# Eight transformer layers on eight cores: other PSUM banks for the attention stages, no warm-up matmuls at one layer end

## The edit

The scores of steps 3, 4 and 5 move to other banks, and so do the turned probabilities of most steps and the weighed values of steps 0 and 1; the waits of scores, turn and weigh follow the new owners. The maxima of steps 2 and 3 are taken in two instructions instead of one, with the reciprocals of step 1 between them. In layer 0 the weights of step 2 of the schedule (the second half of Wv) are rounded, and their low part taken, one double step later. The matmuls on the identity at the end of layer 6 (16 and 4 calls of matmul) are gone; the ones before layer 0 stay.

```diff
-ROUND_FIRST = [(1, 2), (3,), (4, 5), (6, 7), (8, 9, 10), (11,)]
+ROUND_FIRST = [(1,), (2, 3), (4, 5), (6, 7), (8, 9, 10), (11,)]
...
-        score_tiles = [psS[0], psS[1], psTM, psTM, psS[1], psS[1], psS[0], psS[0]]
-        score_at = [0, 0, 0, GT, 0, GT, 0, GT]
+        score_tiles = [psS[0], psS[1], psTM, psS[0], psTM, psTM, psS[0], psS[0]]
+        score_at = [0, 0, 0, 0, 0, GT, 0, GT]
...   turned_bank
-            return psS[1 if s in (4, 5) else 0][:, s % 2, :]
+            return psS[0 if s in (6, 7) else 1][:, s % 2, :]
+        def weighed_two(n):
+            return psT if n else psS[0][:, 0, :]
...   weighed_bank
-            return psS[1][:, 0, 0:GT] if s == PAIRS - 1 else psT[:, s % 2 * GT:(s % 2 + 1) * GT]
+            return psS[1][:, 0, 0:GT] if s == PAIRS - 1 else weighed_two(s // 2)[:, s % 2 * GT:(s % 2 + 1) * GT]
...   round_two on ScalarE and low_two on VectorE: psT becomes weighed_two(n)
...   attention on VectorE
+                maxima(ph, 2)
                 reciprocals(ph, 1)
-                maxima_of_two(ph, 2)
+                maxima(ph, 3)
...   scores on TensorE
-                if s == 4:
-                    pe.wait_ge(exp_done, quad(ph, 1) + 1)
+                if s in (3, 4):
+                    pe.wait_ge(exp_done, quad(ph, 0 if s == 3 else 2) + 1)
                 if s == 6:
-                    pe.wait_ge(pt_ready, quad(ph, 3) + 1)
+                    pe.wait_ge(o_lo, o_use(ph, 1) + 1)
...   turn
-                if KIND[ph] != L1 and s in (4, 6):
+                if KIND[ph] != L1 and s in (0, 6):
                     pe.wait_ge(*normed(ph, s + 1))
...   weigh
-                if s == 0:
-                    pe.wait_ge(exp_done, quad(ph, 3) + 1)
-                if s in (2, 4, 6):
+                if s in (0, 2):
+                    pe.wait_ge(exp_done, quad(ph, s + 3) + 1)
+                if s in (4, 6):
                     pe.wait_ge(o_lo, o_use(ph, s - 1) + 1)
...   layer_end on TensorE
-                    if not PLACES[ph][3]:
-                        warm(psT, WARM)
                     turn_x(ph + 1)
-                    if not PLACES[ph][3]:
-                        warm(psT, WARM // 4)
```

More of the change, by code:

```diff
@@ L611, in round_two @@
                 act.wait_ge(pv_full, o_use(ph, n + 1) + 1)
-                act.activation(OH[:, n:n + 2, :], psT.rearrange("p (s n) -> p s n", s=2), ACT.Copy).then_inc(o_hi, 2)
+                act.activation(OH[:, n:n + 2, :], weighed_two(n).rearrange("p (s n) -> p s n", s=2), ACT.Copy).then_inc(o_hi, 2)
             def round_o(ph, n):
@@ L840, in maxima @@
                     heads = score_tiles[s][:, :, 0:GT].rearrange("p e (b n) -> p e b n", b=B)
-                    to = negmax[:, 0:8].rearrange("p (e q b) -> p e q b", e=2, q=2)[:, :, s, :]
+                    at = s // 2 % 2 * 8
+                    to = negmax[:, at:at + 8].rearrange("p (e q b) -> p e q b", e=2, q=2)[:, :, s % 2, :]
                 dve.reduce_max(to, heads, AX_X, negate=True).then_inc(max_ready, 1)
@@ L882, in low_two @@
                 dve.wait_ge(o_hi, o_use(ph, n + 1) + 1)
-                dve.tensor_tensor(OL[:, n:n + 2, :], psT.rearrange("p (s n) -> p s n", s=2), OH[:, n:n + 2, :].bitcast(F32),
-                                  ALU.subtract).then_inc(o_lo, 2)
+                dve.tensor_tensor(OL[:, n:n + 2, :], weighed_two(n).rearrange("p (s n) -> p s n", s=2),
+                                  OH[:, n:n + 2, :].bitcast(F32), ALU.subtract).then_inc(o_lo, 2)
             def low_o(ph, n):
```

## The program it belongs to

```python
def attention(x, ctx, Wq, Wk, Wv, Wo, bo):          # h = layernorm(x) goes in as x
    q = (x @ Wq).reshape(b, n, HEADS, D_HEAD)
    k = (ctx @ Wk).reshape(b, m, HEADS, D_HEAD)
    v = (ctx @ Wv).reshape(b, m, HEADS, D_HEAD)
    sim = jnp.einsum('bihd,bjhd->bhij', q, k) * SCALE
    attn = jax.nn.softmax(sim, axis=-1)
    out = jnp.einsum('bhij,bjhd->bihd', attn, v).reshape(b, n, HEADS * D_HEAD)
    return out @ Wo + bo
...
u, gate = jnp.split(h @ Wp + bp, 2, axis=-1)
x = (u * jax.nn.gelu(gate, approximate=False)) @ W2 + b2 + x
```

## Baseline

| | before |
|---|---|
| device time, median of 3 (lowest to highest) | 310.98 us (309.46 to 311.6) |
| the profiled execution: its own time, its span on the slowest core | 310.23 us, 308.4 us |
| spans of the eight cores | 305.2 to 308.4 us |
| TensorE busy | 289.1 us (94%) |
| VectorE, ScalarE, GpSimd busy | 57%, 64%, 67% |
| chain that ended last | PE 65%, DVE 15%, ACT 10%, DMA 5%, POOL 3%, issue 2% |
| instructions | 6484 |

### One profiled run, no edit

How to read it: one execution, slowest core, us unless ns; L and a number is a source line. 1 busy time by engine, 2 the same in 40 slices (tenths; PEclk the granted TensorE clock), 3 DMA queues, 4 the chain that set the end, 5 groups by cost and what they waited for, 6 DMA issues and landing times.

```text
span 308.4 us, 6484 instructions; the slowest of 8 cores (305.2 to 308.4 us)
## 1 busy us (share of the span) xinstructions
PE 289.1 (94%) x2464; PEld 265.7 (86%) x2464; DVE 176.8 (57%) x454; ACT 197.4 (64%) x559; POOL 206.4 (67%) x119
## 2 busy tenths in 40 slices
PE   6997899997999999999999997999998999799995
PEld 5996789896999998999999786988987878699995
DVE  4763553767627343166545966766465576666533
ACT  2667775469975974855563569946785646992331
POOL 2488479355993998698884056998798835698000
PEclk9998999999999999999999999999999999999999
DMA  6999537940367377667446020357442640000000
GB/s 166 201 266 261 150 70 216 226 124 0 86 193 202 104 171 236 177 131 211 139 136 199 7 68 2 108 173 203 134 138 68 194 148 2 2 2 0 2 0 34
DMA packets 28318, 38.19 MB, mean 124 GB/s; under 512 B 2560, under 2 KB 17920, under 8 KB 28160
## 3 DMA queue, kind: packets, MB, share of 16 engines
q1 hardware_dynamic: 28144, 37.77, 44.1%
q10 hardware_dynamic: 144, 0.02, 0.0%
HBM read 37.52 MB, written 0.26 MB: 122 GB/s over the span
## 4 chain that ended last, share of the span: by engine, by line
PE 65%; DVE 15%; ACT 10%; DMA 5%; POOL 3%; issue 2%; DVEq 0%; ACTq 0%
ACT Pr L605 8%; PE psG L1057 8%; PE psG L1058 7%; PE psG L1059 7%; PE psTM L1223 6%; PE psTM L1057 6%; PE psTM L1058 5%; PE psTM L1059 5%; DMA raw<-in_L_xattn_a_Wv 4%; PE psS L1191 3%; PE psS L1208 3%; PE psS L1330 2%; POOL WL L512 2%; DVE PT L870 2%; DVE negmax L849 2%
## 5 line engine op out<-in xcount | busy, mean ns | idle before, releaser
L512 POOL TENSOR_TENSOR WL<-raw,WH 128x1024 fp32r<-128x1024 f32 x65 | 154.0, 2394 | 45.2 <-ACT WH L580 45.1
L580 ACT ACTIVATE WH<-raw 128x1024 fp32r<-128x1024 f32 x66 | 68.6, 1068 | 5.7 <-DMA raw<-in_L_xattn_a_Wv 5.7
L519 POOL TENSOR_TENSOR Pr<-Pr,rsum 128x512 f32<-128x512 f32 x39 | 41.5, 1067 | 26.2 <-DVE rsum L858 25.6
L1057 PE MATMUL psG<-hTh,WH 128*128 128x256 f32 x192 | 56.9, 296 | 0.0
L605 ACT ACTIVATE Pr<-psS,negmax 128x128 f32<-128x128 f32 x136 | 47.7, 379 | 11.1 <-DVE negmax L842 11.0
L1058 PE MATMUL psG<-hTl,WH 128*128 128x256 f32 x192 | 54.5, 284 | 0.0
L1059 PE MATMUL psG<-hTh,WL 128*128 128x256 f32 x192 | 54.4, 283 | 0.0
L1057 PE MATMUL psTM<-WH,OH 128*128 128x256 f32 x144 | 42.9, 298 | 0.0
L874 DVE TENSOR_SCALAR QK<-psG 128x512 f32<-128x512 f32 (+1 forms) x48 | 26.4, 556 | 26.0 <-PE psG L1059 24.2
L1058 PE MATMUL psTM<-WL,OH 128*128 128x256 f32 x144 | 40.6, 282 | 0.0
L1059 PE MATMUL psTM<-WH,OL 128*128 128x256 f32 x144 | 40.6, 282 | 0.0
(11 more groups left out here) (120 smaller groups left out, 597.3 us busy)
## 6 DMA issues: line engine op xcount, KB each, us to landing
raw<-in_L_xattn_Wq SPq DMA_DIRECT2D x10, 512.0 KB, 4.7
raw<-in_L_xattn_Wo SPq DMA_DIRECT2D x10, 512.0 KB, 4.3
raw<-in_L_xattn_a_Wo SPq DMA_DIRECT2D x4, 512.0 KB, 11.5
raw<-in_L_xattn_Wk SPq DMA_DIRECT2D x8, 256.0 KB, 4.9
raw<-in_L_xattn_Wk SPq DMA_DIRECT2D x16, 128.0 KB, 5.4
raw<-in_L_xattn_ff_Wp SPq DMA_DIRECT2D x8, 256.0 KB, 3.7
raw<-in_L_xattn_Wv SPq DMA_DIRECT2D x8, 256.0 KB, 3.4
raw<-in_L_xattn_Wv SPq DMA_DIRECT2D x16, 128.0 KB, 4.0
```

Of the source, the lines that this page charges most:

```text
L512: pool.tensor_tensor(WL[:, i % SLOTS, part], raw[:, i % RAWS, part], WH[:, i % SLOTS, part].bitcast(F32), ALU.subtract).then_inc(lo_done[" ...
L519: pool.tensor_tensor(p4, p4, rsum[:, s % RING, :].unsqueeze(2).to_broadcast([P, 4, P]), ALU.mult).then_inc(p_ready, 1)
L580: act.activation(WH[:, i % SLOTS, :], raw[:, i % RAWS, :], ACT.Copy).then_inc(hi_done, 1)
L1057: pe.matmul(ps, lh, rh, start=start, stop=False, skip_group_check=True)
```

## Forecast, written ahead of the run

TensorE, busy for 94% of the span, was taken to bound the kernel. 311.0 us less gains of 8.1 (3.6 + 3.6 + 0.9), plus 1.9 for clock and 1.1 for later loads, gave 305.9 us; range 302.5 to 309.5 us.

## On the chip

The edit saved 1.5% of the run time.

| | before | after |
|---|---|---|
| device time, median (lowest to highest) | 311.22 us (309.46 to 311.6) | 305.97 us (305.68 to 306.81) |
| ratio, 95% interval | | 0.9847 [0.9804, 0.9889] |
| profiled execution: own time, span on the slowest core | 310.23 us, 308.4 us (core 7) | 306.81 us, 305.0 us (core 4) |
| spans of the eight cores | 305.2 to 308.4 us | 301.9 to 305.0 us |

The page of the kernel after, slowest core: busy time by engine, granted clock in 40 slices, and the chain that ended last.

The account below looks back on a forecast made before the run.

Parts of the forecast that it names:

- The scores of step 6 no longer wait for the copies out of their bank.: Five sixteen-head attention layers: new banks remove TensorE's wait for the copies emptying that bank, 5.2 us in five waits.
- The exponentials of step 2 start as soon as step 2's own maxima are there.: Attention layers: split maxima close ScalarE's 1.37 us gap, shortening the first weighing's wait (3.1 us in three).
- GpSimd gives part of the gain back at the turns of steps 4 and 5, so a cross layer gains 1.2 us and the self layer 0.9 us.: Later attention layers: GpSimd's normalising and low parts hold those turns; 1.2 us for each of three cross layers, 0.9 us second self.
- The joint wait at the turn of step 0: Turn 0 waits for steps 0 and 1; part of the strongest opposing case, 312.5 us; chance of slower 0.08.
- Layer 0 gains 3.6 us, less 1.1 us for later loads.: Layer 0: exponentials before Wv rounding earn 2.1 us (gap) and 1.5 us (clock); 1.1 us allowed for later low parts, loads.
- Taking out the warming matmuls earns nothing and costs 1.9 us of clock, in the turn and the first 3 us of the last layer.: End of layer 6: the turn of x waits for Z anyway; the longer idle stretch halves the clock, losing 1.9 us.
- the sum of 305.9 us: Whole kernel: forecast time, from 311.0 us less 8.1 us of gains, plus 1.9 us clock loss and 1.1 us allowance.

## Looking back

### Why the time was right, and which step was not

The main cause of the gain is the new assignment of PSUM banks together with the maxima of steps 2 and 3 taken one by one. With the banks, their waits and the split maxima alone, on the kernel before, the layers 1, 4, 5 and 6 took 36.41, 32.48, 42.75 and 32.43 us, against 37.48, 33.55, 43.74 and 33.51 us before: 4.2 us, the whole gain of these layers. How much the split maxima would give on the old banks was not tried. What remains of the 5.25 us is a gain in layer 0 less a loss of 1.2 to 2.4 us in the last layer.

*The scores of step 6 no longer wait for the copies out of their bank.* Right: 5.2 us of waits in five attention layers went. What it is worth differs by layer, which I had not seen. With this wait alone put back, the second self layer (layer 5, attention to x itself) went from 42.75 to 43.79 us, all of its gain, but the cross layers 4 and 6 (attention to the context) grew by 0.3 us only.

*The exponentials of step 2 start as soon as step 2's own maxima are there.* Right: ScalarE's gap of 1.37 us before them is gone. Layer 6 of the changed kernel, core 4:

```profile
254.62 0.24 ACT L609 ACTIVATION_READ_ACCUMULATOR Pr<-psS,negmax 128x1 f32 x1
254.80 0.37 ACT L609 ACTIVATE Pr<-psTM,negmax 128x128 f32<-128x128 f32 x1
```

In the cross layers this is the larger part: with the maxima of steps 2 and 3 released together again, layer 4 went from 32.49 to 33.36 us, while the second self layer stayed at 42.73 us.

*GpSimd gives part of the gain back at the turns of steps 4 and 5, so a cross layer gains 1.2 us and the self layer 0.9 us.* The sizes were close (1.06 to 1.09 and 0.99 us); the place was wrong, and this is the step that failed. Layer 6 on core 7, TensorE's first projection, scores of step 6 and turns of steps 4 and 6, before and then after:

```profile
253.88 0.34 PE L1085 MATMUL psG<-hTh,WH 128*128 128x256 f32 x1
...
269.15 1.16 PE L1191 MATMUL psS<-KC,QK 64*128 64x128 f32 x16 [1.11 <-DVE PT L870]
...
271.26 1.09 PE L1208 MATMUL psS<-ident,Pr 128*128 128x128 f32 x8
...
276.39 1.04 PE L1208 MATMUL psS<-ident,Pr 128*128 128x128 f32 x8
```

```profile
247.02 0.34 PE L1091 MATMUL psG<-hTh,WH 128*128 128x256 f32 x1
...
260.26 1.16 PE L1197 MATMUL psS<-KC,QK 64*128 64x128 f32 x16
...
262.48 1.09 PE L1214 MATMUL psS<-ident,Pr 128*128 128x128 f32 x8
...
268.39 1.09 PE L1214 MATMUL psS<-ident,Pr 128*128 128x128 f32 x8 [0.18 <-POOL Pr L523]
```

Counted from the layer's start, the scores of step 6 come 2.0 us earlier than before and the turn of step 4 still 1.9 us (15.46 against 17.38 us); the turn of step 6 only 1.1 us (21.37 against 22.51 us). There GpSimd's list puts two low parts of weight blocks, 4.73 us, ahead of the normalising that this turn waits for. With the normalising ahead of the second of them the turn came 0.34 us earlier, and layers 4 and 6 took 32.10 and 32.04 us instead of 32.49 and 32.42 us. So GpSimd's list takes 0.34 us of the 0.8 us that the lead loses between the two turns. The other 0.4 us go at the weighings of steps 4 and 5, where TensorE's weight loads (PEld) wait for VectorE's copies. These stand behind a low part that waits 1.03 us for ScalarE, which does a weight rounding first. Layer 6 of the changed kernel, core 7:

```profile
262.10 1.10 ACT L584 ACTIVATE WH<-raw 128x1024 fp32r<-128x1024 f32 x1
...
263.79 0.69 DVE L888 TENSOR_TENSOR OL<-psTM,OH 128x512 fp32r<-128x512 f32 x1 [1.03 <-ACT OH L616]
...
265.13 0.42 PEld L1229 LDWEIGHTS psTM<-PT,V 128*64 128x64 f32 x8 [0.34 <-DVE PT L875]
...
265.92 0.42 PEld L1229 LDWEIGHTS psTM<-PT,V 128*64 128x64 f32 x8 [0.38 <-DVE PT L875]
```

In the kernel before, these weight loads had no such wait. Moving ScalarE's rounding wasn't tried. The joint wait at the turn of step 0, which was feared to take back the gains, does not show: TensorE waited 0.5 us for normalising in the three cross layers together, all of it at the turn of step 6.

*Layer 0 gains 3.6 us, less 1.1 us for later loads.* Mis-sized. Between the slowest cores it gained 2.05 us (51.93 to 49.88 us). Cores without a late load took 48.7 us before and 47.7 us after, so 1.0 us of this is probably the banks, as in layer 5, which is not shown for this layer and had no term in the sum. That leaves an estimated 1.0 us for the order and the later loads, where 2.5 us were counted. The order did what I said, with the first weighing on the slowest core 16.5 us into the layer instead of 18.7 us; but the late loads came back elsewhere. After, layer 0, core 4: ScalarE's roundings of Wv and Wo, and TensorE's wait for the context's split behind them.

```profile
26.20 1.06 ACT L584 ACTIVATE WH<-raw 128x1024 fp32r<-128x1024 f32 x1 [1.31 <-DMA raw<-in_L_xattn_a_Wv]
...
28.65 1.06 ACT L584 ACTIVATE WH<-raw 128x1024 fp32r<-128x1024 f32 x1 [1.39 <-DMA raw<-in_L_xattn_a_Wo]
...
31.90 0.39 PE L1063 MATMUL psG<-hTh,WH 128*128 128x256 f32 x1 [2.64 <-DVE cS L831]
```

ScalarE rounds both blocks ahead of the context, and a load that is late then holds the context instead of the exponentials. On core 0, second with 49.72 us, the late loads were earlier ones that the order does not move (ScalarE waited 3.19 us for another block of Wv and 0.91 us for one of Wq). What the order is worth in time stays open: the changed kernel with the old order, on another chip, took 0.9873 [0.9811, 0.9935] of the kernel before, the changed kernel 0.9847 [0.9804, 0.9889].

*Taking out the warming matmuls earns nothing and costs 1.9 us of clock, in the turn and the first 3 us of the last layer.* The mechanism was right and the cost near, but the stretch at half clock was forecast too short and each us of it too dear. The turn of x waited for Z with them and without them. Without them TensorE stood still for 3.97 us, had half its clock for 6.8 us, and the last layer took 19.1 to 20.4 us instead of 17.9 us; with them put back alone it took 17.9 us again. On the slowest core 6.0 us of the half clock lay in the last layer and cost 2.45 us, 0.41 us for each. The Trainium skill, page "TensorE: Matmul & The Clock Gate", section "Terms", puts the penalty at the time of low clock times one minus the share granted. By that these 6.0 us would cost an estimated 3.0 us; the layer was 2.45 us longer, and the measurement decides.

So it is luck that the sum of 305.9 us met the measured 305.97 us so closely. Against the two profiled executions its errors all go one way: the gain of the attention layers was 0.3 us too high, that of layer 0 with its allowance 0.4 us too high, the clock's loss 0.5 us too low, and 0.4 us more lay behind TensorE's last matmul. The sum promised 5.1 us where the profiled spans differ by 3.4 us. The medians differ by 5.25 us because a quick execution of before and the slowest of after were profiled.

### What to carry to other kernels

Where several stages share PSUM banks, ask of each bank which copy or exponential must end before it can be written, and which instruction of the next stage comes too early for that; here two such waits were worth 1 us in each of four attention layers. A wait that is taken away earns only up to the next fixed list, so follow the lead along the layer, stage by stage, to where it shrinks, and look there at what the other engines have put ahead. Matmuls that nobody reads can still pay: those at the layer end cost no time and kept 1.2 to 2.4 us of clock.

### What the runs showed of the hardware that was not expected

Around the 3.97 us of standing still at the end of layer 6 the granted clock was 0.50 for 6.8 us on every core of the changed kernel (on core 1 from 277.4 us, while TensorE still stood still, on core 4 from 280.3 us, when it had begun again), and for 10.2 us on one core each of two of its variants (with the maxima released together, and with the old rounding order). After the 2.10 us gap in layer 0 of the kernel before it was 0.50 for 3.4 us, while a gap of 1.7 us at the same place on core 1 left it at 1.00. On the two other chips the same and nearly the same kernels had a granted clock of 0.81 in the middle of dense work (0.81 from 20.4 to 31.0 us with TensorE busy 10.04 of 10.60 us, on a core of the kernel with the old rounding order), and the kernel before took 326.5 and 319.9 us instead of 311.2 us. The Trainium skill, page "TensorE: Matmul & The Clock Gate", Part 1, names a state of 13/16 of the clock as a peak-current limit of a whole die. The level agrees; the whole die does not: with the banks alone cores 2 and 3 had 0.81 from 92.9 to 108.0 us and cores 0 and 1 of the same die 1.00, and in the seven runs on these chips the stretches came to pairs of cores (0 and 1, 2 and 3, 4 and 5, 6 and 7). On the first chip neither kernel shows the state.
